# Order of the expert blocks on VectorE and GpSimd in the tail of an attention and mixture-of-experts kernel

**Trace summary.** How to read it: one execution, slowest core, us unless ns; L and a number is a source line. 1 busy time by engine, 2 the same in 40 slices (tenths; PEclk the granted TensorE clock), 3 DMA queues, 4 the chain that set the end, 5 groups by cost and what they waited for, 6 DMA issues and landing times.

```text
span 1382.9 us, 38121 instructions
## 1 busy us (share of the span) xinstructions
PE 1295.5 (94%) x13443; PEld 981.9 (71%) x13443; DVE 1163.7 (84%) x2658; ACT 909.4 (66%) x1574; POOL 798.9 (58%) x664
## 2 busy tenths in 40 slices
PE   4489999999999999999999999999999999769997
PEld 1156677777777777777777777777777777669897
DVE  4669999999999999999999999999999898435343
ACT  2456677777777777777777777777776666436564
POOL 2444465666666666666666666666665546335344
PEclk9999999999999999999999999999999999989999
DMA  2232221112211112221111222111121002125542
GB/s 58 55 75 59 58 63 38 48 44 44 49 48 44 43 50 47 44 43 48 48 45 43 45 48 49 42 45 47 45 39 38 21 21 70 49 75 154 155 126 62
DMA packets 137929, 76.87 MB, mean 56 GB/s; under 512 B 93673, under 2 KB 131326, under 8 KB 137744
## 3 DMA queue, kind: packets, MB, share of 16 engines
q1 hardware_dynamic: 131088, 57.32, 18.8%
q0 software_dynamic: 6656, 17.12, 3.5%
HBM read 34.70 MB, written 19.25 MB: 39 GB/s over the span
## 4 chain that ended last, share of the span: by engine, by line
PE 59%; DVE 20%; issue 10%; POOL 4%; ACT 3%; DMA 1%; SPq 1%; DVEq 0%; POOLq 0%; ACTq 0%
PE ps_s L1147 19%; PE ps_o L1329 10%; PE ps_o L1332 10%; DVE rest L1008 7%; PE ps_s L1221 5%; PE ps_m L1157 4%; PE ps_s L1209 3%; PE ps_m L1253 2%; PE ps_s L1211 2%; POOL rq L486 2%; DVE qs L802 2%; DVE ss L779 1%; ACT sq L616 1%; DVE qn L788 1%; PE ps_m L1297 1%
## 5 line engine op out<-in xcount | busy, mean ns | idle before, releaser
L639 ACT ACTIVATE probs<-ps_s 128x1024 f32<-128x1024 f32 x512 | 524.4, 1024 | 220.8 <-PE ps_s L1147 220.3
L1008 DVE TENSOR_TENSOR rest<-probs 128x1024 bf16<-128x1024 f32 x512 | 639.4, 1251 | 3.5 <-ACT probs L639 3.1
L1147 PE MATMUL ps_s<-q_T,k_T 128*128 128x512 f16 x2048 | 527.8, 380 | 5.4 <-DMA q_T<-qs 3.9
L1329 PE MATMUL ps_o<-v_hl,probs 128*128 128x129 bf16 x4096 | 520.7, 220 | 8.9 <-DVE rest L1008 5.0
L1332 PE MATMUL ps_o<-v_hl,rest 128*128 128x129 bf16 x4096 | 520.1, 220 | 0.0
L1329 PEld LDWEIGHTS ps_o<-v_hl,probs 128*128 128x128 bf16 x4096 | 398.8, 98 | 90.5 <-DVE rest L1008 26.7
L1332 PEld LDWEIGHTS ps_o<-v_hl,rest 128*128 128x128 bf16 x4096 | 401.0, 98 | 50.4 <-issue 0.3
L491 POOL TENSOR_TENSOR o_sum<-o_raw 128x256 f32<-128x256 f32 x128 | 141.2, 1103 | 261.0 <-ACT o_raw L685 260.3
L1147 PEld LDWEIGHTS ps_s<-q_T,k_T 128*128 128x128 f16 x2048 | 192.4, 100 | 131.2 <-DMA q_T<-qs 4.4
L486 POOL TENSOR_TENSOR rq<-zz,power 128x10 f32<-128x10 f32 x64 | 178.7, 2793 | 54.7 <-DVE zz L781 54.7
L471 POOL DMA_INDIRECT routed_rows<-pay,dest_i x64 | 100.9, 1576 | 54.3 <-issue 53.3
(11 more groups left out here) (173 smaller groups left out, 1592.4 us busy)
## 6 DMA issues: line engine op xcount, KB each, us to landing
q_T<-routed_rows SPq DMA_DIRECT2D x72, 194.0 KB, 2.5
x_in<-in_L_attn_x_dram SPq DMA_DIRECT2D x64, 64.0 KB, 2.4
x_res<-in_L_attn_x_dram SPq DMA_DIRECT2D x64, 64.0 KB, 2.1
pay<-mod_rows SPq DMA_DIRECT2D x64, 64.0 KB, 3.2
pj_in<-n_L_ffn_expert_proj_dram SPq DMA_DIRECT2D x8, 256.0 KB, 4.0
fc_sb<-in_L_ffn_expert_fc_dram SPq DMA_DIRECT2D x8, 256.0 KB, 3.4
routed_rows<-filler SPq DMA_DIRECT2D x8, 194.0 KB, 3.1
rows_f<-mod_rows SPq DMA_DIRECT2D x8, 192.0 KB, 3.6
```

Of the source, the lines that this page charges most:

```text
L639: a.activation(probs[:, k % RING, :], ps_s[:, k % 2, :, :].rearrange("p k n -> p (k n)"), ACT.Exp).then_inc(s_exp, 1)
L1008: v.tensor_tensor(rest[:, s % RING, :], pr, top(pr), ALU.subtract).then_inc(s_rest, 1)
L1147: last = te.matmul(ps_s[:, s2 % 2, jc, :], k_T[:, kp, part, ch * P:(ch + 1) * P], q_T[:, kp, half, h, :], start=(part == 0), stop=(part == 1))
L1329: te.matmul(o, top(probs[:, s1 % RING, :])[:, cols_], vv, start=(jj == 0 and jc == 0 and it % 2 == 0), stop=False, skip_group_check=True)
```

**Old kernel.**

| what | value |
|---|---|
| median of 3 runs | 1382.97 us (1382.95 to 1383.97) |
| profiled execution | 1384.77 us, its span 1382.9 us |
| PE busy | 1295.5 us (94%) |
| VectorE (DVE), ScalarE (ACT), GpSimd (POOL) busy | 84%, 66%, 58% |
| PE busy in 1210 to 1225 us, granted clock | 9.45 of 15 us, 0.85 |
| PE busy in 1225 to 1240 us, granted clock | 9.55 of 15 us, 0.73 |
| PE busy in 1255 to 1270 us, granted clock | 14.99 of 15 us, 1.00 |
| PE busy in 1285 to 1300 us, granted clock | 12.06 of 15 us, 0.77 |
| starts of DVE pay L1022 on the chain of waits | 1191.12, 1201.68, 1212.64, 1224.89, 1236.98 us |

**Task.**

```
h  = layernorm(x) * (1 + ca) + sa
xn = layer_norm(h) * norm_g ;  q, k, v = xn @ Wq, xn @ Wkv
q, k = 4 * l2norm(q), 4 * l2norm(k)          # 8 heads of q, one of k and v
out = softmax(q k^T) v ;  x = x + ga * (layer_norm(out @ Wout) * out_norm_g)
h  = layernorm(x) * (1 + cb) + sb            # "second normed row"
e  = argmax(h @ router_w^T)
x  = x + gb * (square(relu(h @ fc[e])) @ proj[e])
```

**Modification.** In the last seven macro steps VectorE has its own places for the blocks. The odd block, which stood at the end of slot 2 (behind the statistics of the output norm), stands at the end of slot 4 (behind x1). The even block, which stood at the end of slot 5, stands at the end of slot 0 of the next step, behind the second normed row (`pay`, L1022). All other engines take the second block of a step in slot 6 in place of slot 5. GpSimd takes the first root of a step ahead of a block's scatter, and the second ahead of the other scatter; the row sends of a step come behind the first scatter. SyncE fills one region end with each of the blocks from 13 on, and its wait for the addresses and their reads stand ahead of block 13's load in place of at block 30; VectorE works on `late_map` one block earlier.

```diff
--- before.py
+++ after.py
@@ -341,9 +341,17 @@
                 return ()
             if M == NT:
                 return {1: (-3, -2), 4: (-1,), 6: (0,)}.get(s, ())
-            return {n: (2 * (M - NT) - 1 + k,) for k, n in enumerate((2, 5))}.get(s, ())
+            return {n: (2 * (M - NT) - 1 + k,) for k, n in enumerate((2, 6))}.get(s, ())
 
         TAIL_LAST = 2 * (HT + 2)
+
+        def vector_turns(M, s):
+
+            if not isinstance(M, int) or M < NT:
+                return ()
+            if M == NT:
+                return {1: (-3, -2), 4: (-1,)}.get(s, ())
+            return {0: (2 * (M - NT) - 2,), 4: (2 * (M - NT) - 1,)}.get(s, ())
 
         def stages(j, *parts):
 
@@ -435,17 +443,14 @@
 
             sweep(sp, macro)
 
-            def fill_ends():
-
-                sp.wait_ge(f_m2, FILL_STEPS)
-                ends = nc.values_load_multi_w_load_instructions(
-                    fill_i[0:1, :], engines=[mybir.EngineType.SP], min_val=0, max_val=E * CAP - P)[1]
-                for e in range(E):
+            sp.wait_ge(f_m2, FILL_STEPS)
+            ends = nc.values_load_multi_w_load_instructions(
+                fill_i[0:1, :], engines=[mybir.EngineType.SP], min_val=0, max_val=E * CAP - P)[1]
+
+            for j in range(TAIL_LAST + 1, NBLK):
+                e = j - TAIL_LAST - 1
+                if e < E:
                     sp.dma_start(rows_dram[bass.ds(ends[e], P), :], filler[:]).then_inc(f_fill, 16)
-
-            for j in range(TAIL_LAST + 1, NBLK):
-                if j + LD_AHEAD == J1 - BR:
-                    fill_ends()
                 if j + LD_AHEAD == J1:
                     sp.wait_ge(f_m2, M2_STEPS)
                     for k in range(PR):
@@ -519,10 +524,10 @@
                     rsqrt_qk(t)
                 if known(M - 1, 0, NT):
                     norm_o(2 * M - 1, 1, mm // 4, 2 * (mm % 4) + 1, 0)
-                finish_at(M, 2)
                 both = cols(ta, r1)
                 if both:
                     rsqrt_1(M + 9, both)
+                finish_at(M, 2)
                 if m % 4 in (2, 3) and known(M - 10, 0, NT) and not (after_last(b) and m == 6):
                     grp = group_of(b, m)
                     k0 = (m - 10) % PR if m % 4 == 2 else (m - 9) % PR
@@ -532,8 +537,6 @@
                 if after_last(b) and m == 6:
                     for n in range(4):
                         send_rows(M - 10 + n, (m - 10) % PR + n, b, group_of(b, m))
-                finish_at(M, 4)
-                finish_at(M, 5)
                 if known(M, 0, NT):
                     sum_o(2 * M, 0)
                     norm_o(2 * M, 0, m // 4, 2 * (m % 4),
@@ -1104,13 +1107,13 @@
                                             ALU.is_equal).then_inc(s_ch, 1)
                     if final(b) and 3 <= m < 6:
                         early_map(NS * (m - 3) + s - 4)
-                    for j in tail_turns(M, s):
+                    for j in vector_turns(M, s):
                         expert_turn(j)
 
             sweep(dve, macro)
-            for j in range(TAIL_LAST + 1, NBLK):
+            for j in range(TAIL_LAST, NBLK):
                 expert_turn(j)
-                late_map(j - TAIL_LAST - 1)
+                late_map(j - TAIL_LAST)
 
         @block.tensor
         def _(pe):
```

**After the run.** New time over old: 0.9948, so faster.

The changed kernel takes 1376.40 us (median of 5 runs, 1375.36 to 1377.35) against 1383.97 us (1382.95 to 1384.03, 5 runs) before: a ratio of 0.9948 with a 95% interval of 0.9933 to 0.9962, 7.6 us less. The profiled execution took 1377.35 us, its span is 1375.5 us.

The account below looks back on a forecast made before the run. In the last 200 us a loop through VectorE and GpSimd was taken to hold TensorE. Turns gain 8.5 us, region ends lose about 1 us: net 7 us, with slower clock possibly taking some, 1377 us, range 1370 to 1383 us.

Parts of the forecast that it names:

- The products: In the root loop after the last attention tile: products run while VectorE is at the loop's other half, leaving the path.
- the sum: Four turns of the root loop, 8 + 10.7 + 10.7 + 8 = 37.4 us against 45.9, a gain of 8.5 us.
- the fills: At the region ends: spreading saves seven issues, 4 us of queue time, but this part loses about 1 us.
- the scatters to stay on it: In the root loop: POOL sends each scatter ahead of the next root, 1.95 us with its handoff, within 4.04 us root to root.
- The loop's new length: Per turn of the root loop: 8 us, with 2.7 us for row sends in two of the four turns.
- the half turn without sends: The loop's other half, from root through pay and block to scatter, estimated at 3.9 us.
- the turns before: Old root loop: one turn took 12.12 us, and starts of the pay row lay 45.9 us apart over four turns.
- The detour's price: Old region ends: register reads, first fill and a 2.74 us load behind them, about 4.8 us in all.
- the stall: Behind block 13: map wait and reads (3.1 us) ahead of load 19, costing 4 to 5 us plus slow-clock time.
- The strongest way to be slower: Early fill wait starves TensorE by 8 us or more, dropping its clock, while sends eat the turns' gain: 1387 us.
- the sends' share: In two of four turns, two row sends of 1.11 us each stand between scatter and root, 2.7 us with gaps.

**Why the prediction was right, and where its terms were off.**

Forecast: 1377 us, range 1370 to 1383; measured 1376.4 us, 7.6 us faster. The time came out, but not every step that led to it. The products left the path in part only, one term was missing from the sum, and errors of opposite sign cancelled: the lead at block 10 was 1.8 us more than forecast and the fills, forecast to lose 1 us, by the blocks came out 0.4 us ahead, against 3.6 us lost in blocks 11 to 13, which the sum had at nothing. That the net is within 1 us of the forecast 7 us is partly luck.

**The cause of the gain.** In the kernel before, a loop of 12 us through VectorE and GpSimd held two scatters and a product: finish a block, scatter it, take the root behind the scatter, norm the row, transpose it, multiply, finish. The change moves GpSimd's scatters behind its roots, which gives each block half a turn between its finish and the root that used to wait for its scatter. That alone, in the kernel before with nothing else changed, took 1374.5 us against 1383.6 and cut four turns from 48.7 to 37.4 us: this is the main cause of the measured gain. The prediction had it the other way: the products were to leave the path and the scatters to stay on it. With GpSimd's order alone the scatters left it for the most part and the product stayed (VectorE waited 9.2 us for products from 1190 to 1230 us), and the gain was there all the same. The full change spends the half turn otherwise: VectorE finishes each block half a turn later, so that the product has time and the scatter again stands between the finish and the root. Its four turns take 38.9 us. With the new order on GpSimd but VectorE's blocks in slots 2 and 6, they took 37.6 us and the kernel 1373.0 us. The slack of half a turn hides the products or the scatters, and either is worth about the same; VectorE's later places gained nothing here. Up to the finish of block 10 the changed kernel (1233.89 us) is 1.2 us ahead of the one with GpSimd's order alone (1235.13 us), but with VectorE's blocks back it is there at 1233.70 us too; what is left for this small lead is the other engines' slot 6, which was not tried alone, or chance. The later places can't be tried with GpSimd's old order, since GpSimd would wait for a block that VectorE takes behind the very root that GpSimd owes it.

The clock is not what shortened the changed kernel's turns, though it may have a part where GpSimd's order was changed alone. From 1210 to 1220 us the granted clock was 0.83 before, 0.66 in the changed kernel and 1.00 with GpSimd's order alone. The changed kernel's turn there took 10.4 us against 12.2 before, at the lower clock. With GpSimd's order alone the down product on the chain took 1.15 us where it had taken 1.83 us before, and how much of that kernel's gain comes this way was not separated.

**The loop's new length.** The prediction said that products leave the path, that scatters stay on it, and that turns take 8 and, with row sends, 10.7 us: 37.4 us for four. The roots show 9.1, 11.4, 10.4 and 7.9 us, 38.9 in all. The picture holds whole in the third turn: between 1208.74 and 1219.16 us the chain has scatters, sends and roots and no product, and the half turn without sends takes 3.85 us where 3.9 was estimated. In the last turn one product is on the chain again. In the first, and in the second up to 1201.20 us, the chain is TensorE's own products one behind another, with the ranks of a token group behind them: there the products did not leave the path, and these two turns took 1.1 and 0.7 us more than forecast, the others 0.3 and 0.1 us less. Against this, the turns before were taken from the starts of the second normed row (45.9 us). That left out the wait ahead of the first row, which started at 1191.12 us before and at 1188.9 us after; from root to root they took 48.7 us. So by block 10 the lead is 10.3 us, where 8.5 were forecast.

**The missing term.** No step of the sum had blocks 11 to 13, and there 3.6 us were lost (10.3 us from block 10 to 13 against 6.6 before). VectorE's new place for the odd block is behind the ranks of the last group; nothing in that step needs the root loop, so TensorE runs at its own pace, and the split that it needs stands in line behind a wait of 1.78 us. With that one block put ahead of the ranks the kernel took 1373.4 us, and blocks 10 to 13 took 7.0 us, not 10.3. In the profiled execution of the changed kernel the granted clock was also 0.82 to 0.84 from 1236 to 1246 us; with only the fills placed elsewhere it was 1.00 there and the same blocks took 8.6 us, in two runs. So the late place costs about 2 us by itself and the clock made up the rest in that execution. Why the clock fell there in one and not in the others stays open.

**The fills.** Forecast was a loss of about 1 us: a detour that cost 4.8 us replaced by a stall of 4 to 5 us and slow-clock time. Measured by the blocks, 5.7 us went and 5.3 us came. The fills alone measured 1.0003 of the kernel before (0.9994 to 1.0012): no difference is measured, and a loss of 1 us would still lie within that interval. The detour's price was set too low, at 4.8 us. The reason given for the stall, that the wait for the addresses and the reads come right behind block 13 with a load due two blocks later, is shown: the next load started at 1248.23 us, and with the same fills four blocks later at 1238.03 us, where the stall is gone and the kernel takes 1370.8 us.

**The strongest way to be slower**, that the early wait starves TensorE by 8 us or more and the sends eat the turns' gain, did not happen: the stall was 5.3 us with its slow clock, and the sends' share, put at 2.7 us with their gaps in each of two turns, was in the sum.

**What to carry to other kernels.**

When an in-order engine serves two streams, a call moved by one place gives slack once: check which work it hides, and do not spend it a second time by moving the producer later as well. After such a reorder, look for the steps in which the loop does not bind, because there the later place is pure delay. A one-time detour of a loading engine (address reads, fills) can be free when it is spread and starts where the engine is ahead: here from block 17 on. Neither half is enough. All eight fills at once cost 5.7 us although they stood far from the addresses' making, and spread one to a block they cost 5.3 us directly behind the step that they wait for.

**What the runs showed of the hardware.**

Fills of 194 KB each, taken in turn with the loads, drove the DMA engines to 82% busy and 233 GB/s from 1250 to 1265 us, and TensorE kept 14.93 of 15 us at full clock. I had taken their writes for a possible cost.

An indirect scatter keeps GpSimd 1.03 us, and the next root starts 1.07 us behind the scatter's start (1211.52 to 1212.59 us). The Trainium skill ("Perfetto Trace Analysis", section GPSIMD Engine Instruction) advises timing this engine by the spacing of starts and not by a reported duration; here the two agree within 0.04 us, and all turns above are measured from start to start.
